# Fused attention with group norm: the twelve max units of a group, placed in six steps instead of eight

## The chip, the cores and the metric

One core of one Trainium2 chip runs the whole program. The metric is the device time of one execution in microseconds (us), as the median of several runs. Times in the profile come from one profiled execution.

## What is computed

The input `x` is 2 images of 64 x 48 tokens with 512 channels, so S = 3072 tokens an image. The layer is attention over a group-normed `x`, with a relative position bias, 8 heads of 64 channels, and a residual:

```python
qkv = x_flat @ w_qkv                                   # x_flat: group norm of x, as (b, s, 512)
attn = jnp.einsum('bhqd,bhkd->bhqk', q, k) * scale
attn = attn + _rel_bias(rel_row_tab, rel_col_tab, h, w)[None]
attn = jax.nn.softmax(attn, axis=-1)
out = jnp.einsum('bhqk,bhkd->bhqd', attn, v)
...
x = x + out @ w_out
```

All of it is float32; the two bias tables are scaled up by 64, so the maximum of each row has to be taken before the exponential.

## The kernel before

The program has three stages. The first normalises `x` and projects it to q, k and v (to about 455 us). The second is the attention over 16 pairs of image and head, called heads here (to about 3762 us). The third is the output projection. The change lies in the second alone.

**Groups and steps.** A head has NG = 6 groups of GQ = 512 queries, and a group has NP = 12 steps. In step s TensorE forms the scores of 256 keys against the 512 queries of the group (`score_pair`, lines 586 and 590, into two banks of PSUM), ScalarE takes their exponential into `pT` (`exp`, line 740), and one step later TensorE multiplies them by v (`products`, line 603). The exponential needs the maximum of each query's row beforehand. So while group g is at work, the maxima of group g + 1 are formed: NU = 12 **max units** a group, unit u for 128 queries (u // 3) and 1024 keys (u % 3). TensorE makes a rough score of the unit (`max_unit`, line 556, two matmuls on the two halves of the array's rows, into two banks), and VectorE adds the bias and takes the maximum in one pass out of PSUM (line 1015). After the third unit of a set of queries VectorE forms the negated maximum (line 1021). In step 11 TensorE turns the four of them into a row (`max_rows`, line 565), which ScalarE copies into `q_rows` (line 733) for the scores of the next group.

**Where the units stand.** The list `UNIT_STEP` names the step of each unit. From it comes `FILLS`, the order in which scores S and units M of a group fill PSUM, and their places: fill k takes slot k % 3 of three slots (`NSLOT`), each of two banks. A fill waits until the fill three places ahead of it has been drained (`drained`): a score by its exponential, a unit by VectorE's maximum. TensorE goes through a step in the order: fills of the step, then the products of the step before, then (in step 3) the row sums, line 611, or (in step 6) the broadcast of the inverse sums, line 618.

```python
FILLS = [f for s in range(NP) for f in [("S", s)] + [("M", u) for u in range(NU) if UNIT_STEP[u] == s]]
...
if s > 0:
    products(it, g, s - 1)
elif not (first and g == 0):
    products(*before(it, g), NP - 1)
```

**VectorE's order.** In each step VectorE first does what the step has besides units, then the step's units. Besides units it has: in step 1 `add_half` (line 1053: the two halves of the group's output out of PSUM, after which the bank may be written again, so `products(0)` waits for it through `o_summed`); in step 2 `merge` (lines 1042 and 1044: VectorE's and GpSimd's sums of the exponentials); in step 4 `inverse` (line 1048); in step 7 `output` (line 1061); in steps 3, 5, 7, 9 and 11 `add_pair` (line 1035: acc_d += pT of the step before); in steps 10 and 11 of five of the six groups `low_rows` (line 994). GpSimd adds the odd pairs (`add_pair`, line 847, in steps 4, 6, 8, 10 and step 0 of the next group), makes the diagonal of inverse sums (line 856, step 5), and builds tables ahead (the list `BUILDS`): a bias table ("E", line 810) in step 1 of each group and in step 8 of groups 0, 2 and 3, and a row table ("R", line 823) in step 6 of all groups but group 1.

**pT.** Four buffers hold the exponentials (PT = 4): `exp` of step s waits until step s - 4 has been multiplied and added (`pair_free`). The adds of steps 0 and 2 are one instruction, VectorE's `add_pair` in step 3, so `exp` of step 4 waits for it. In the prediction ad2, ad6 and ad8 are VectorE's add_pair of steps 2, 6 and 8, ap3 and ap7 GpSimd's of steps 3 and 7; E1 and E8 are the bias builds of steps 1 and 8, and R the row build of step 6.

Of the kernel before, what the change touches and what calls it, by code (L numbers as in the profile page):

```python
# [70 lines left out]

UNIT_STEP = [0, 1, 1, 3, 3, 4, 5, 6, 6, 8, 8, 9]
PT = 4

FILLS = [f for s in range(NP) for f in [("S", s)] + [("M", u) for u in range(NU) if UNIT_STEP[u] == s]]
NSLOT = 3
# [31 lines left out]
def attention_kernel(nc, xT, w_qkv, w_out, row_win, col_win, row_rows, col_rows, col_less, neg_lo,  # L110
                     onehots, ident_in, avg_in, outT):
    with ExitStack() as ctx:
# [181 lines left out]
        def after(it, g):  # L294
            return (it, g + 1) if g + 1 < NG else (it + 1, 0)
# [194 lines left out]
        def _(pe):  # L490
# [47 lines left out]
            def drained(it, g, fill, has_units):  # L538

                back, (kind, n) = user_before(FILLS.index(fill), lambda f: f[0] == "S" or has_units)  # L540
                G = it * NG + g - back
                if kind == "M":
                    wait(pe, unit_maxed, NU * (G + 1) + n + 1)
                else:
                    wait(pe, exp_done, NP * G + n + 1)
# [25 lines left out]
            def score_pair(it, g, s, slot):  # L571

                G = it * NG + g
                if s == 0:
                    pe.wait_ge(q_lo_in[g % 2], 16 * (NG // 2 * it + g // 2 + 1))
                    pe.wait_ge(max_row_set, G + 1)
                    pe.wait_ge(k_rows_in[g % 2], 16 * NQB * (NG // 2 * it + g // 2 + 1))
                    pe.wait_ge(k_rows_set, NQB * NCB * (G + 1))
                if g == 0 and s % (NP // NCB) == 0:
                    pe.wait_ge(k_st_in[s // (NP // NCB)], 16 * (it + 1))  # L580
                for h in range(2):
                    j = 2 * s + h
                    bank = ps_slot[slot][:, h, :]
                    for qb in range(NQB):
                        n = GQ // NQB
                        nc.tensor.matmul(  # L586
                            bank[:, qb * n:(qb + 1) * n], k_rows[0:KB, g % 2, qb, j * 128:(j + 1) * 128],
                            q_rows[0:KB, g % 2, qb * n:(qb + 1) * n], start=(qb == 0), stop=False,
                            skip_group_check=True)
                    mm = nc.tensor.matmul(bank, k_st[:, j * 128:(j + 1) * 128], q_hi[:, g % 3, :],  # L590
                                          start=False, stop=True, skip_group_check=True)
                mm.then_inc(pair_filled, 1)
# [36 lines left out]
            def head(it, first, last):  # L629
                for g in range(NG):  # L630
                    has_units = not (last and g == NG - 1)
                    for s in range(NP):
# [6 lines left out]
                        for kind, n in FILLS:  # L639
                            if kind == "S" and n == s:  # L640
                                drained(it, g, (kind, n), has_units)
                                score_pair(it, g, n, FILLS.index((kind, n)) % NSLOT)
                            elif kind == "M" and UNIT_STEP[n] == s and has_units:
                                drained(it, g, (kind, n), has_units)
# [252 lines left out]
        def _(dve):  # L897
# [100 lines left out]
            def max_unit(it, g, u):  # L998

                G, t, c = it * NG + g, u // NCB, u % NCB  # L1000
                U = NU * G + u
                tile = g * GT + t
                cb, a = tile // NA, tile % NA
                if isinstance(G, int) and G == 0 and t == 0:
                    dve.wait_ge(bias_ready, c + 1)
                elif g % 2 == 0 and u == 0:
                    dve.wait_ge(bias_ready, NCB * (NCB * it + cb + 1))


                dve.reg_add(unit_reg, unit_reg, 1)  # L1010
                dve.wait_ge(stats_step, 3)
                dve.wait_ge(unit_filled, unit_reg)
                row = (IMG_H - TR - TR * a) * CB
                slot = u % NSLOT if isinstance(U, int) and U < NU else FILLS.index(("M", u)) % NSLOT
                nc.vector.tensor_tensor_reduce(  # L1015
                    out=junk[:, c, :], in0=ps_slot[slot].rearrange("p a n -> p (a n)"),
                    in1=bias[:, cb, c, row:row + KU], scale=1.0, scalar=LOWEST,
                    op0=ALU.add, op1=ALU.max, accum_out=maxes[:, g % 2, t, c:c + 1]).then_inc(unit_maxed, 1)
                if c == NCB - 1:
                    dve.wait_ge(unit_maxed, U + 1)  # L1020
                    nc.vector.tensor_reduce(neg_max[:, g % 2, t:t + 1], maxes[:, g % 2, t, :], AX_X, ALU.max,
                                            negate=True).then_inc(max_ready, 1)
# [49 lines left out]
            def head(it, first, last):  # L1072
                for g in range(NG):
                    for s in range(NP):
# [11 lines left out]
                        if not (last and g == NG - 1):  # L1086
                            for u in range(NU):
                                if UNIT_STEP[u] == s:
                                    max_unit(*after(it, g), u)
# [97 lines left out]
```

## Time and profile before

| | us |
|---|---|
| median of 3 runs | 3927.79 (3927.34 to 3930.17) |
| the profiled execution | 3924.47 |
| its span in the profile | 3922.7 |
| TensorE matmul busy | 3670.3 (94%) |
| VectorE busy | 3000.8 (76%) |
| GpSimd busy | 2315.4 (59%) |
| ScalarE busy | 2180.8 (56%) |

The span runs from the first to the last instruction; the rest of the execution's own time lies around it. A matmul's end is modelled in the profile, so a busy TensorE is not one at its peak: the distance between the starts of two matmuls tells more than how long one took. Where a row says `[1.80 <-DVE neg_max L1021]`, the engine sat idle for 1.80 us before the instruction, and VectorE's neg_max of line 1021 ended that.

### The profile page before, as it was taken

What the parts mean: (1) busy time and instruction counts of PE and PEld (TensorE: products, weight loads), DVE (VectorE), ACT (ScalarE), POOL (GpSimd) and SP (SyncE); (2) the same over time, 40 slices, a digit from 0 to 9 for tenths busy, and PEclk for the clock granted to TensorE, in tenths of its full rate; (3) what the DMA queues carried; (4) which work ended last, traced back from release to release, by engine and by line L of the source; (5) the groups of instructions that cost most, each with busy time, mean ns of one, the idle gap of its engine ahead of it and who ended that gap; (6) DMA issues with size and microseconds to landing.
All of it is one profiled execution on the core that took longest, in us unless ns stands there. A gap on an engine that the chain in (4) does not pass through costs nothing.

```text
span 3922.7 us, 55435 instructions
## 1 busy us (share of the span) xinstructions
PE 3670.3 (94%) x17480; PEld 1990.6 (51%) x17480; DVE 3000.8 (76%) x4107; ACT 2180.8 (56%) x2180; POOL 2315.4 (59%) x1109
## 2 busy tenths in 40 slices
PE   4999689999999999999999999999999999999979
PEld 4888444444444444444444444444444444444457
DVE  6222378887988888888888888888888878888734
ACT  2222256666666666666666666666666666666621
POOL 0000357676767677777767667767676767676420
PEclk9999799999999999999999999999999999999989
DMA  6655723333342424242434343334333333334246
GB/s 222 164 160 162 186 45 81 92 79 84 72 92 63 108 65 108 63 96 60 106 68 104 68 99 71 86 70 96 77 79 92 81 88 71 87 70 100 62 152 246
DMA packets 222320, 390.12 MB, mean 99 GB/s; under 512 B 125408, under 2 KB 127712, under 8 KB 208736
## 3 DMA queue, kind: packets, MB, share of 16 engines
q1 hardware_dynamic: 222048, 386.54, 40.1%
q8 instruction: 165, 2.70, 0.3%
q14 instruction: 107, 0.88, 0.1%
HBM read 147.39 MB, written 88.08 MB: 60 GB/s over the span
## 4 chain that ended last, share of the span: by engine, by line
PE 78%; issue 10%; DVE 9%; ACT 1%; DMA 1%; DVEq 0%; SPq 0%; POOL 0%; POOLq 0%; ACTq 0%
PE ps L603 24%; PE ps L586 16%; PE ps L590 11%; PE ps L529 10%; PE ps L556 8%; DVE junk L1015 4%; PE ps L672 3%; PE ps L611 2%; PE ps L618 2%; DVE rows L994 2%; DVE acc_d L1035 2%; ACT pT L740 1%; PE ps L565 1%; DVE o_sum L1053 1%; DMA v_stage<-in_w_qkv 1%
## 5 line engine op out<-in xcount | busy, mean ns | idle before, releaser
L740 ACT ACTIVATE pT<-ps 128x1024 f32<-128x1024 f32 x1152 | 1180.2, 1024 | 1062.7 <-PE ps L590 1057.8
L1015 DVE CUSTOM_DVE_ANT_0 junk<-ps,bias 128x1024 bf16<-128x1024 f32 x1152 | 1376.7, 1220 | 429.8 <-PE ps L556 428.2
L847 POOL TENSOR_TENSOR acc_p<-acc_p,pT 128x1024 f32<-128x1024 f32 x384 | 1004.9, 2617 | 530.5 <-ACT pT L740 525.9
L603 PE MATMUL ps<-pT,v_sb 128*64 128x512 f32 x4608 | 1249.0, 620 | 4.6 <-DVE o_sum L1053 0.4
L586 PEld LDWEIGHTS ps<-q_rows,k_rows 127*128 127x128 f32 x4608 | 786.3, 190 | 871.4 <-issue 584.1
L586 PE MATMUL ps<-q_rows,k_rows 127*128 127x256 f32 x4608 | 1037.3, 307 | 35.8 <-issue 35.6
L590 PE MATMUL ps<-q_hi,k_st 128*128 128x512 f32 x2304 | 913.0, 396 | 0.0
L1035 DVE TENSOR_TENSOR acc_d<-acc_d,pT 128x1024 f32<-128x1024 f32 x384 | 613.9, 1599 | 34.1 <-ACT pT L740 29.1
L726 ACT ACTIVATE k_rows<-rows 64x1024 fp32r<-64x1024 f32 x576 | 607.6, 1055 | 30.5 <-DVE rows L994 16.4
L556 PE MATMUL ps<-k_mov,q_hi 64*128 64x512 f32 x2304 | 490.0, 470 | 57.4 <-DVE maxes L1015 40.8
L810 POOL TENSOR_TENSOR bias<-row_t,col_t 128x1920 bf16<-128x1920 f32 x144 | 536.5, 3727 | 4.8 <-DMA col_t<-in_col_win 4.5
L847 POOL TENSOR_TENSOR acc_p<-pT 128x1024 f32<-128x1024 f32 x96 | 240.5, 2505 | 431.3 <-ACT pT L740 431.3
L590 PEld LDWEIGHTS ps<-q_hi,k_st 128*128 128x128 f32 x2304 | 436.8, 190 | 0.0
L603 PEld LDWEIGHTS ps<-pT,v_sb 128*64 128x64 f32 x4608 | 228.8, 135 | 333.7 <-issue 295.7
L994 DVE SCALAR_TENSOR_TENSOR rows<-rows,neg_lo_t,rows_sum 64x896 fp32r<-64x896 f32 x156 | 316.6, 2031 | 13.7 <-ACT rows L752 9.7
L556 PEld LDWEIGHTS ps<-k_mov,q_hi 64*128 64x128 f32 x2304 | 191.4, 186 | 265.8 <-issue 200.9
L856 POOL TENSOR_SCALAR diag<-ident,inv_t 128x128 f32<-128x128 f32 x384 | 278.7, 744 | 34.3 <-DVE inv_t L1048 34.3
L803 POOL MEMSET ones<- 128x64 f32 x1 | 0.2, 152 | 448.5 <-DMA v_scratch<-v_stage 448.5
L823 POOL TENSOR_TENSOR rows_sum<-rrow_t,rcol_t 128x1792 f32<-128x1792 f32 x78 | 253.2, 3246 | 3.5 <-POOL rcol_t L831 2.3
L971 DVE SCALAR_TENSOR_TENSOR qk_stage<-ps,qk_stage 128x512 fp32r<-128x512 f32 x96 | 65.1, 690 | 147.4 <-ACT qk_stage L702 147.4
L529 PE MATMUL ps<-x_hi,w_hi 128*128 128x512 f32 x384 | 150.6, 392 | 8.2 <-DVE x_lo L960 7.9
L702 ACT ACTIVATE qk_stage<-ps 128x512 fp32r<-128x512 f32 x96 | 57.3, 597 | 178.3 <-PE ps L529 161.1
(74 smaller groups left out, 2749.1 us busy)
## 6 DMA issues: line engine op xcount, KB each, us to landing
k_rows<-k_mov SPq DMA_DIRECT2D x192, 768.0 KB, 9.2
q_scratch<-qk_stage SPq DMA_DIRECT2D x96, 256.0 KB, 3.8
k_scratch<-qk_stage SPq DMA_DIRECT2D x96, 256.0 KB, 3.2
q_hi<-q_scratch SPq DMA_DIRECT2D x192, 128.0 KB, 8.4
k_mov<-k_scratch SPq DMA_DIRECT2D x96, 256.0 KB, 4.9
k_st<-k_scratch SPq DMA_DIRECT2D x48, 512.0 KB, 4.1
x_sb<-in_xT SPq DMA_DIRECT2D x8, 1536.0 KB, 11.5
v_scratch<-v_stage SPq DMA_DIRECT2D x48, 256.0 KB, 2.6
```

The costliest lines, as they stand in the source:

```text
L529: mm = nc.tensor.matmul(bank, lhs, rhs, start=(k == 0), stop=(k == len(steps) - 1))
L556: mm = nc.tensor.matmul(ps_slot[slot][:, half, :], q_hi[side, g % 3, t * 128:(t + 1) * 128], k_mov[side, c * KU + half * 512:c * KU + (hal ...
L586: nc.tensor.matmul(bank[:, qb * n:(qb + 1) * n], k_rows[0:KB, g % 2, qb, j * 128:(j + 1) * 128], q_rows[0:KB, g % 2, qb * n:(qb + 1) * n], ...
L590: mm = nc.tensor.matmul(bank, k_st[:, j * 128:(j + 1) * 128], q_hi[:, g % 3, :], start=False, stop=True, skip_group_check=True)
L603: mm = nc.tensor.matmul(ps_o[h * D:(h + 1) * D, :], v_sb[:, 2 * s + h, :], pT[:, s % PT, h, :], start=(s == 0), stop=(s == NP - 1))
L726: nc.scalar.activation(k_rows[D:128, g % 2, qb, c * KU:(c + 1) * KU], rows[D:128, c - g // 2 + NCB - 1, first_row * CB:first_row * CB + KU ...
L740: nc.scalar.activation(pT[:, s % PT], ps_slot[slot], ACT.Exp).then_inc(exp_done, 1)
L810: nc.gpsimd.tensor_tensor(bias[:, cb, kb, :].rearrange("p (u j) -> p u j", j=CB), row_t[:].unsqueeze(2).to_broadcast([128, UR, CB]), col_t ...
L847: nc.gpsimd.tensor_tensor(acc_p[:], src, pT[:, s % PT], ALU.add).then_inc(pool_added, 1)
L994: nc.vector.scalar_tensor_tensor(out=r, in0=r.bitcast(F32), scalar=neg_lo_t[D:128], in1=sums[D:128, at], op0=ALU.mult, op1=ALU.add).then_i ...
L1015: nc.vector.tensor_tensor_reduce(out=junk[:, c, :], in0=ps_slot[slot].rearrange("p a n -> p (a n)"), in1=bias[:, cb, c, row:row + KU], sca ...
L1035: nc.vector.tensor_tensor(acc_d[:], src, pT[:, s % PT], ALU.add).then_inc(dve_added, 1)
```

## The change

Only the list of steps changes:

```diff
-UNIT_STEP = [0, 1, 1, 3, 3, 4, 5, 6, 6, 8, 8, 9]
+UNIT_STEP = [0, 0, 2, 2, 4, 4, 6, 6, 7, 7, 9, 9]
```

The order of the fills and their slots, which follow from it (S is a score, M a unit, the number behind the slash the slot):

```
before  S0/0 M0/1 S1/2 M1/0 M2/1 S2/2 S3/0 M3/1 M4/2 S4/0 M5/1 S5/2 M6/0 S6/1 M7/2 M8/0 S7/1 S8/2 M9/0 M10/1 S9/2 M11/0 S10/1 S11/2
now     S0/0 M0/1 M1/2 S1/0 S2/1 M2/2 M3/0 S3/1 S4/2 M4/0 M5/1 S5/2 S6/0 M6/1 M7/2 S7/0 M8/1 M9/2 S8/0 S9/1 M10/2 M11/0 S10/1 S11/2
```

The first place is TensorE at steps 0 and 1 of a group. L586 and L590 are the scores, L556 x2 is one unit, L556 x4 are two, L603 the products. Before:

```order
L590 MATMUL ps<-q_hi,k_st 128x512
L556 MATMUL ps<-k_mov,q_hi 128x512 x2
L603 MATMUL ps<-pT,v_sb 64x512 x2
L586 MATMUL ps<-q_rows,k_rows 128x256 x2
L590 MATMUL ps<-q_hi,k_st 128x512
L586 MATMUL ps<-q_rows,k_rows 128x256 x2
L590 MATMUL ps<-q_hi,k_st 128x512
L556 MATMUL ps<-k_mov,q_hi 128x512 x4
L603 MATMUL ps<-pT,v_sb 64x512 x2
```

Now:

```order
L590 MATMUL ps<-q_hi,k_st 128x512
L556 MATMUL ps<-k_mov,q_hi 128x512 x4
L603 MATMUL ps<-pT,v_sb 64x512 x2
L586 MATMUL ps<-q_rows,k_rows 128x256 x2
L590 MATMUL ps<-q_hi,k_st 128x512
L586 MATMUL ps<-q_rows,k_rows 128x256 x2
L590 MATMUL ps<-q_hi,k_st 128x512
L603 MATMUL ps<-pT,v_sb 64x512 x2
```

Unit 1 has moved from step 1 to step 0, unit 2 to step 2; the second L603 row, `products(0)`, now follows a step without a unit.

The second place is VectorE from `add_half` (L1053) to the add of steps 0 and 2 (L1035). An L1015 pair with L1010 is one unit. Before:

```order
L1053 TENSOR_TENSOR o_sum<-ps,o_sum 64x512
L1010 REGISTER_ALU
L1015 ISA junk,maxes<-ps,bias 128x1024
L1015 ISA maxes 128x1
L1010 REGISTER_ALU
L1015 ISA junk,maxes<-ps,bias 128x1024
L1015 ISA maxes 128x1
L1021 TENSOR_REDUCE neg_max<-maxes 128x1
L1042 TENSOR_TENSOR acc_d<-acc_d,acc_p 128x1024
L1044 TENSOR_TENSOR acc<-acc_d 128x512
L1035 TENSOR_TENSOR acc_d<-pT 128x1024
```

Now (ahead of the first row stand units 0 and 1, where before stood unit 0 alone):

```order
L1053 TENSOR_TENSOR o_sum<-ps,o_sum 64x512
L1042 TENSOR_TENSOR acc_d<-acc_d,acc_p 128x1024
L1044 TENSOR_TENSOR acc<-acc_d 128x512
L1010 REGISTER_ALU
L1015 ISA junk,maxes<-ps,bias 128x1024
L1015 ISA maxes 128x1
L1021 TENSOR_REDUCE neg_max<-maxes 128x1
L1010 REGISTER_ALU
L1015 ISA junk,maxes<-ps,bias 128x1024
L1015 ISA maxes 128x1
L1035 TENSOR_TENSOR acc_d<-pT 128x1024
```

Units 1 and 2 stood between add_half and the merge; now units 2 and 3 stand between the merge and the add.

The third place is VectorE from ad8 (L1035) to the last negated maximum (L1021). Before:

```order
L1035 TENSOR_TENSOR acc_d<-acc_d,pT 128x1024
L1010 REGISTER_ALU
L1015 ISA junk,maxes<-ps,bias 128x1024
L1015 ISA maxes 128x1
L1021 TENSOR_REDUCE neg_max<-maxes 128x1
```

Now:

```order
L1035 TENSOR_TENSOR acc_d<-acc_d,pT 128x1024
L1010 REGISTER_ALU
L1015 ISA junk,maxes<-ps,bias 128x1024
L1015 ISA maxes 128x1
L1010 REGISTER_ALU
L1015 ISA junk,maxes<-ps,bias 128x1024
L1015 ISA maxes 128x1
L1021 TENSOR_REDUCE neg_max<-maxes 128x1
```

Unit 10, which stood ahead of ad8, now stands behind it.

## Rows read from the trace of the kernel before

**Rows 1.** Page, part 1: busy time, share of the span, instructions.
```profile
PE 3670.3 (94%) x17480; PEld 1990.6 (51%) x17480; DVE 3000.8 (76%) x4107; ACT 2180.8 (56%) x2180; POOL 2315.4 (59%) x1109
```

**Rows 2.** Waits of TensorE from 500 to 3762 us: total, times, longest.
```profile
PE ps L565 <- DVE neg_max L1021: 67.9, 46, 2.2
```

**Rows 3.** Timeline of TensorE: max_rows at the end of seven groups (start, duration).
```profile
2131.87 0.33 PE L565 MATMUL ps<-ident_r,neg_max 128*128 128x128 f32 x1
...
2167.69 0.33 PE L565 MATMUL ps<-ident_r,neg_max 128*128 128x128 f32 x1 [1.29 <-DVE neg_max L1021]
...
2201.12 0.33 PE L565 MATMUL ps<-ident_r,neg_max 128*128 128x128 f32 x1
...
2235.26 0.33 PE L565 MATMUL ps<-ident_r,neg_max 128*128 128x128 f32 x1 [1.80 <-DVE neg_max L1021]
...
2270.04 0.33 PE L565 MATMUL ps<-ident_r,neg_max 128*128 128x128 f32 x1 [1.27 <-DVE neg_max L1021]
...
2303.47 0.33 PE L565 MATMUL ps<-ident_r,neg_max 128*128 128x128 f32 x1
...
2335.73 0.33 PE L565 MATMUL ps<-ident_r,neg_max 128*128 128x128 f32 x1
```

**Rows 4.** Timeline of TensorE, steps 0 to 3 of group 2 of head 8.
```profile
2203.72 0.50 PE L586 MATMUL ps<-q_rows,k_rows 127*128 127x256 f32 x2
...
2204.84 0.50 PE L556 MATMUL ps<-k_mov,q_hi 64*128 64x512 f32 x2
...
2206.28 0.51 PE L586 MATMUL ps<-q_rows,k_rows 127*128 127x256 f32 x2
...
2209.09 0.50 PE L586 MATMUL ps<-q_rows,k_rows 127*128 127x256 f32 x2
...
2211.24 0.51 PE L586 MATMUL ps<-q_rows,k_rows 127*128 127x256 f32 x2
```

**Rows 5.** Timeline of VectorE, the same group.
```profile
2205.50 1.23 DVE L1015 CUSTOM_DVE_ANT_0 junk<-ps,bias 128x1024 bf16<-128x1024 f32 x1 [2.91 <-PE ps L556]
...
2207.03 0.68 DVE L1053 TENSOR_TENSOR o_sum<-ps,o_sum 64x512 f32<-64x512 f32 x1 [0.30 <-ACT o_sum L746]
2208.07 1.23 DVE L1015 CUSTOM_DVE_ANT_0 junk<-ps,bias 128x1024 bf16<-128x1024 f32 x1 [0.36 <-PE ps L556]
...
2209.22 1.22 DVE L1015 CUSTOM_DVE_ANT_0 junk<-ps,bias 128x1024 bf16<-128x1024 f32 x1
...
2210.66 1.23 DVE L1042 TENSOR_TENSOR acc_d<-acc_d,acc_p 128x1024 f32<-128x1024 f32 x1
...
2212.72 1.23 DVE L1035 TENSOR_TENSOR acc_d<-pT 128x1024 f32<-128x1024 f32 x1
...
2229.96 3.92 DVE L1035 TENSOR_TENSOR acc_d<-acc_d,pT 128x1024 f32<-128x1024 f32 x1
```

**Rows 6.** Timeline of GpSimd, the same group: E1, ap3, R, E8.
```profile
2206.33 3.47 POOL L810 TENSOR_TENSOR bias<-row_t,col_t 128x1920 bf16<-128x1920 f32 x1
2213.58 2.59 POOL L847 TENSOR_TENSOR acc_p<-pT 128x1024 f32<-128x1024 f32 x1 [3.78 <-ACT pT L740]
...
2222.81 3.24 POOL L823 TENSOR_TENSOR rows_sum<-rrow_t,rcol_t 128x1792 f32<-128x1792 f32 x1 [0.17 <-POOL rcol_t L831]
...
2229.32 3.47 POOL L810 TENSOR_TENSOR bias<-row_t,col_t 128x1920 bf16<-128x1920 f32 x1
```

**Rows 7.** Timeline of TensorE: unit 2 in step 1 of the next group.
```profile
2242.79 0.50 PE L556 MATMUL ps<-k_mov,q_hi 64*128 64x512 f32 x2 [0.74 <-DVE maxes L1015]
```

**Rows 8.** TensorE after a wait; that window's busy times, granted clock third from last.
```profile
907.28 0.64 PE L586 MATMUL ps<-q_rows,k_rows 127*128 127x256 f32 x2 [2.26 <-issue]
...
907.50:910.90 3.40, 3.40 (x12) 1.67 (x11) 0.82 (x1) 1.02 (x1) 3.40 (x2) 0.50 0.00 0
```

**Rows 9.** Page, part 5: the exponential; busy us, mean ns of one, idle before.
```profile
L740 ACT ACTIVATE pT<-ps 128x1024 f32<-128x1024 f32 x1152 | 1180.2, 1024 | 1062.7 <-PE ps L590 1057.8
```

**Rows 10.** Page, part 6: loads of k_mov; count, KB each, us to landing.
```profile
k_mov<-k_scratch SPq DMA_DIRECT2D x96, 256.0 KB, 4.9
```

## The prediction

> **What bounds the kernel now.** I read the busy shares first, then the waits of TensorE, then one head group by group. TensorE is busy 94% of the span and VectorE 76% [rows 1], so TensorE sets the pace, and the others count where it waits for them. In the attention it waits longest, 67.9 us, for the last negated maximum ahead of max_rows [rows 2]. The starts of max_rows mark the groups of a head [rows 3]: groups 0 to 5 last 35.82, 33.43, 34.14, 34.78, 33.43 and 32.26 us. Group 5 has no wait, so 32.26 us is TensorE's own work. The others show what ends last. In groups 0, 2 and 3, in which GpSimd has the build E8, max_rows waits. In groups 1, 3 and 4 unit 2 waits for VectorE in step 1 [rows 7], which comes late from the low_rows of the group before; with products(0) behind it this costs 33.43 - 32.26 = 1.2 us. Group 0 also holds an "issue" wait of some 2.2 us at its first scores, where the loop over heads turns [rows 8]; I leave it as it is. Without it groups 0, 2 and 3 are 33.6 + 34.1 + 34.8 = 102.5 us and the other three 99.1.
>
> **What the pairs save.** From scores to scores a step with one unit takes 2206.28 - 2203.72 = 2.56 us, with two 2.81, with none 2.15 [rows 4]. One unit alone costs 0.41 and two together 0.66. Four alone and four twos are 4.28 us a group, six twos 3.96: TensorE's work falls by 0.32 to **31.9 us**. Over 95 groups with units that is 30 us, if nothing waits.
>
> **Step 1: products(0).** Times now count from the first scores of the group (2203.72 in the rows). Unit 0 is issued at 1.12 and VectorE starts on it at 1.78; two units in a row start 1.15 apart; add_half takes 0.68 [rows 4, 5]. With units 0 and 1 ahead of it, add_half starts at 1.78 + 2 x 1.15 = 4.08, and products(0) may start at 4.76. TensorE is there at 2.81 (step 0 with two units) + 1.13 (scores) = 3.94. So it waits **0.82 us in every group**, however early VectorE comes. Before, one unit stood there and add_half was done at 3.99, while unit 2 was still to be issued. This replaces the three waits of 1.2 us a head by six of 0.82, and it is more than the 0.32 saved.
>
> Where the trace has VectorE draining last, a unit sooner in PSUM is worth nothing [rows 7]; in group 5, which waits for nothing, it would be worth its 0.32 us [rows 3]. The Trainium skill, "TensorEngine Tiling (Array Packing)", section "Performance Considerations", says that packing speeds up TensorE but not the emptying of PSUM; by that rule alone the 30 us would come to nothing and the sum would stand at no gain, and the trace agrees for the late places only.
>
> **Steps 9 to 11: max_rows.** Ad8 takes 3.92 us where an add alone takes 1.23, and ends 1.09 us after E8 does, 2233.88 against 2232.79 [rows 5, 6]: it stands still while GpSimd's build runs. Unit 11 and its negated maximum come after it, and max_rows starts 2.47 us after the end of E8 [rows 3]. Now units 10 and 11 both stand behind ad8: 2.47 + 1.15 = 3.62 us. When does E8 end? GpSimd works from ap3 to E8 nearly without a pause, and ap3 follows the scores of step 3. These began at 2.56 + 2.81 + 2.15 = 7.52, and ap3 at 9.86 [rows 4, 6]. Now they begin at 2.81 + 2.15 + 0.82 + 2.81 = 8.59, so the chain starts 1.07 later and E8 ends at 29.07 + 1.07 = 30.14. Max_rows comes at 33.76, and the next first scores 2.60 after it (2201.12 to 2203.72), at 36.4. Groups 0, 2 and 3 take 109.1 us for 102.5: **+6.6 us a head**.
>
> **Groups 1, 4 and 5** take 31.9 + 0.8 = 32.7 us each, 98.1 for 99.1. In 4 and 5 the build R holds up ad6 in the same way; it ends at 22.33 + 1.07 = 23.4, ad6 at 24.5, unit 8 at 25.7, and unit 9 after that. The scores of step 9 and unit 10 take their slots, and TensorE asks for the first at about 25. I take 0.6 us in each, between 0 and 1.2. Together +0.2 us a head.
>
> **Step 3: ad2.** Before, the merge came after E1 (2210.66 against 2209.80), and ad2, at 9.00, was ahead of ap3 at 9.86 [rows 5, 6]. Now the merge is due at 4.7, while E1 runs (2.6 to 6.1), and must stand still as ad8 does: it ends at 7.2, its second half near 7.9, then come unit 2 with its negated maximum (1.44) and unit 3 (1.15). Ad2 asks at 10.5, ap3 at 9.86 + 1.07 = 10.93. Half a microsecond of lateness, such as low_rows brings, turns the order. Then ad2 waits for ap3 and ends near 14.5. The exponential of step 4 needs it, and takes 1.02 us [rows 9]: 15.5. The scores of step 5 take its slot and ask at about 14.3 (8.59 + 2.15 + 2.81, and 0.7 for the row sums, a third of what 32.26 leaves over the twelve steps), so they wait 1.2 us. Bounds: nothing, or 1.2 in groups 1, 4 and 5 and half of it in the other three, where the wait for max_rows hides a part: 5.4 a head. I take a third, **1.8**, since the order of the rows is nearer to ad2 ahead.
>
> The Trainium skill, "SBUF — State Buffer", section "Who interferes with whom", has the rule that whichever of the two engines issues first keeps the shared port for its whole instruction and the other is blocked. By it step 3 would cost either nothing or the full 1.2 us, never a share, and with nothing in all groups the sum would be 27 us lower; ad8's 3.92 us agrees with the rule.
>
> **The sum.** 6.6 + 0.2 + 1.8 = 8.6 us a head, 129 us over 15 heads. The last head builds tables in groups 0 and 1 alone: 2.8 us in group 0 and 0.5 in each of four others, 5 us. 3924.5 (the profiled execution) + 134 = 4058.5, and the median of the runs stands 3.3 us above that execution: **4062 us**, 3.4% slower.
>
> After a wait of 2.26 us the granted clock was 0.50 (1.2 of 2.4 GHz) for a window of 3.4 us, and from the scores at 907.28 on TensorE lost about 1.5 us by it [rows 8]; after the wait of 1.80 us its steps kept their lengths. The new waits for max_rows are some 2.5 us, in 46 groups. Bounds: nothing, or 46 x 1.5 = 69 us. I take nothing, as for 1.80, since a slowed step also lets VectorE catch up before the next wait, and keep the 69 for the range.
>
> **Moved at no cost.** SP reloads the second third of k_mov when unit 10 is filled, now in step 9 instead of 8, and unit 1 needs it in step 0 instead of 1. Some 7 us lie between, over two transfers that take 4.9 to land [rows 10]. If the second landed at 10 us, 15 groups would wait 3 us: 45 us, inside the range.
>
> **Rivals.**
> - *Ad8 gets ahead of E8 (faster).* E8 starts 3.27 us after R ends, now at 26.7. Ad8 asks after ad6, unit 8 and unit 9: 24.5 + 1.44 + 1.15 = 27.1. Were VectorE 0.4 us earlier, ad8 would end at 28.3, units 10 and 11 by 31, and max_rows would not wait: groups 0, 2 and 3 take 33.3 us, -2.6 a head, with +0.2 in the others -2.4 x 15 = -36: 3892 us. For: 0.4 us is little. Against: both follow the end of R, and before E8 was 0.64 ahead [rows 5, 6].
> - *Only the saving shows (faster).* If some slack hid all waits alike: 3928 - 30 = 3898 us. Against: the 0.82 us come from durations that are the same in all groups.
> - *The waits replace each other.* If E8 ended no later than before, groups 0, 2 and 3 would take 35.3 us, +3.4, and ad2 never lost: 3928 + 15 x 3.6 + 5 = 3987 us.
> - *Ad2 loses everywhere and the clock falls each time.* 12.2 a head and the 69 us: 3928 + 183 + 5 + 69 = 4185 us.
>
> **Chances.** Forecast 0.70, waits replaced 0.10, ad2 and clock 0.10, ad8 ahead 0.07, only the saving 0.03. A measurement of this kernel can tell 0.2% (8 us) from no change; ad8 ahead in one group of the three would end near that. So faster 0.09, same 0.03, slower 0.88. The range runs from the replaced waits to the forecast with its 69 us of clock: 3985 to 4130 us.
>
> **What would show it.** Right: products(0) idle 0.8 us in each group, released by o_sum of L1053; max_rows waiting 2.5 us or more in groups 0, 2 and 3, ad8 near 4 us ahead of two units; the merge past 2 us where it was 1.23; steps of 2.81 and 2.15 us alone. Wrong: groups of 31.9 us, max_rows without waits, or ad8 at 1.23 us.

## The result and the profile after

The changed kernel takes **4061.82 us** (median of five runs, 4058.17 to 4068.3) against 3927.79 for the kernel before, run on the same chip (five runs, 3924.43 to 3930.17). The ratio is 1.0345, with a 95% interval of 1.033 to 1.0359: slower by 134 us. The forecast was 4062 us. The sum is right, but three of its terms are wrong and cancel, as the experiments show below.

The page of the kernel after, part 1 and two groups of part 5 (busy us, mean ns of one, idle before):

```profile
PE 3704.8 (91%) x17480; PEld 2009.8 (49%) x17480; DVE 3043.0 (75%) x4107; ACT 2180.3 (54%) x2180; POOL 2338.5 (58%) x1109
...
L1042 DVE TENSOR_TENSOR acc_d<-acc_d,acc_p 128x1024 f32<-128x1024 f32 x96 | 189.7, 1976 | 0.0
...
L994 DVE SCALAR_TENSOR_TENSOR rows<-rows,neg_lo_t,rows_sum 64x896 fp32r<-64x896 f32 x156 | 183.7, 1178 | 8.8 <-ACT rows L752 3.9
```

No count of instructions changed on any engine [rows 1]. TensorE (PE) lost three points of its share, so the time came as idle time, and its busy time rose although the pairs should have lowered it: part of its work ran slower. The merge of L1042 now takes 1976 ns in the mean.

The waits of TensorE from 500 to 3850 us in the kernel after (total, times, longest):

```profile
PE ps L565 <- DVE neg_max L1021: 125.4, 46, 2.8
PE ps L603 <- DVE o_sum L1053: 67.5, 85, 0.8
...
PE ps L556 <- DVE maxes L1015: 7.5, 32, 0.3
PE ps L586 <- DVE maxes L1015: 7.1, 20, 2.5
PE ps L586 <- ACT pT L740: 2.1, 2, 1.1
```

The 46 waits for max_rows went from 67.9 us [rows 2] to 125.4, and products(0) of L603 has a wait of 0.8 us in 85 places, where the kernel before has one of 0.4 in all.

The starts of max_rows in head 8 of the kernel after, which answer to [rows 3] (start, duration, idle before):

```profile
2206.07 0.33 PE L565 MATMUL ps<-ident_r,neg_max 128*128 128x128 f32 x1
...
2244.20 0.33 PE L565 MATMUL ps<-ident_r,neg_max 128*128 128x128 f32 x1 [2.72 <-DVE neg_max L1021]
...
2278.52 0.33 PE L565 MATMUL ps<-ident_r,neg_max 128*128 128x128 f32 x1
...
2314.71 0.48 PE L565 MATMUL ps<-ident_r,neg_max 128*128 128x128 f32 x1 [2.71 <-DVE neg_max L1021]
...
2353.29 0.33 PE L565 MATMUL ps<-ident_r,neg_max 128*128 128x128 f32 x1 [2.72 <-DVE neg_max L1021]
...
2386.74 0.33 PE L565 MATMUL ps<-ident_r,neg_max 128*128 128x128 f32 x1
```

Groups 0, 2 and 3 still end in the wait, each 2.7 us. The groups last 38.1, 34.3, 36.2, 38.6, 33.5 and 33.0 us (the last up to the max_rows at 2419.74). Two of these lengths aren't explained by waits: group 1 is 34.32 us here and 32.75 in head 2, group 3 is 38.58 here and 36.25 in head 12, with the same waits of 2.7 and 0.80 us in both. It is the clock (experiment 4).

TensorE in group 2 of head 8 of the kernel after, which answers to [rows 4]:

```profile
2281.11 0.51 PE L586 MATMUL ps<-q_rows,k_rows 127*128 127x256 f32 x2
...
2283.91 0.50 PE L586 MATMUL ps<-q_rows,k_rows 127*128 127x256 f32 x2
...
2285.92 1.08 PE L603 MATMUL ps<-pT,v_sb 128*64 128x512 f32 x4 [0.80 <-DVE o_sum L1053]
2286.93 0.50 PE L586 MATMUL ps<-q_rows,k_rows 127*128 127x256 f32 x2
...
2289.73 0.50 PE L586 MATMUL ps<-q_rows,k_rows 127*128 127x256 f32 x2
```

Step 0 takes 2.80 us from scores to scores, and step 2 the same, as a step with two units should. Step 1 has no unit and should take 2.15; it takes 3.02, and 0.80 of the 0.87 more is the wait of products(0).

VectorE and then GpSimd in the same group, which answer to [rows 5, 6]:

```profile
2285.18 0.68 DVE L1053 TENSOR_TENSOR o_sum<-ps,o_sum 64x512 f32<-64x512 f32 x1
2285.79 2.48 DVE L1042 TENSOR_TENSOR acc_d<-acc_d,acc_p 128x1024 f32<-128x1024 f32 x1
...
2291.53 1.22 DVE L1035 TENSOR_TENSOR acc_d<-pT 128x1024 f32<-128x1024 f32 x1
...
2307.97 4.20 DVE L1035 TENSOR_TENSOR acc_d<-acc_d,pT 128x1024 f32<-128x1024 f32 x1
2312.10 1.21 DVE L1015 CUSTOM_DVE_ANT_0 junk<-ps,bias 128x1024 bf16<-128x1024 f32 x1
...
2313.24 1.21 DVE L1015 CUSTOM_DVE_ANT_0 junk<-ps,bias 128x1024 bf16<-128x1024 f32 x1
```

```profile
2283.73 3.46 POOL L810 TENSOR_TENSOR bias<-row_t,col_t 128x1920 bf16<-128x1920 f32 x1
2292.08 2.92 POOL L847 TENSOR_TENSOR acc_p<-pT 128x1024 f32<-128x1024 f32 x1 [4.90 <-ACT pT L740]
...
2307.64 3.45 POOL L810 TENSOR_TENSOR bias<-row_t,col_t 128x1920 bf16<-128x1920 f32 x1
```

The merge starts while E1 runs (2283.73 to 2287.19) and ends 1.08 us after it. Ad8 does the same at E8 (2307.64 to 2311.09): it asks at 2307.97, a third of a microsecond too late, and ends at 2312.17; units 10 and 11 stand behind it, one after the other, and max_rows behind both. Ad2 at 2291.53 is ahead of ap3 at 2292.08 and takes its plain 1.22 us.

### The profile page after: what moved, and what is told of

Its sections match the earlier page's. It is cut to its first block, busy times and chain, and to the rows that moved or that the text cites. A ratio compares the mean times of both kernels' runs of the same rounds, so it can differ in the third digit from the quotient of the medians.

```text
span 4063.2 us, 55435 instructions
## 1 busy us (share of the span) xinstructions
PE 3704.8 (91%) x17480; PEld 2009.8 (49%) x17480; DVE 3043.0 (75%) x4107; ACT 2180.3 (54%) x2180; POOL 2338.5 (58%) x1109
## 3 DMA queue, kind: packets, MB, share of 16 engines
q1 hardware_dynamic: 222048, 386.54, 38.6%
## 4 chain that ended last, share of the span: by engine, by line
PE 69%; issue 15%; DVE 13%; ACT 1%; DMA 1%; DVEq 1%; POOL 1%; SPq 0%; POOLq 0%; ACTq 0%
PE ps L603 20%; PE ps L586 14%; PE ps L590 10%; PE ps L529 10%; DVE junk L1015 8%; PE ps L556 7%; PE ps L672 3%; PE ps L611 2%; DVE acc_d L1035 2%; PE ps L565 2%; DVE o_sum L1053 1%; PE ps L618 1%; DVE maxes L1015 1%; ACT pT L740 1%; DMA v_stage<-in_w_qkv 0%
## 5 line engine op out<-in xcount | busy, mean ns | idle before, releaser
L1015 DVE CUSTOM_DVE_ANT_0 junk<-ps,bias 128x1024 bf16<-128x1024 f32 x1152 | 1377.4, 1221 | 538.9 <-PE ps L556 528.6
L847 POOL TENSOR_TENSOR acc_p<-acc_p,pT 128x1024 f32<-128x1024 f32 x384 | 1077.1, 2805 | 553.1 <-ACT pT L740 553.0
L603 PE MATMUL ps<-pT,v_sb 128*64 128x512 f32 x4608 | 1281.5, 635 | 67.9 <-DVE o_sum L1053 67.5
L586 PEld LDWEIGHTS ps<-q_rows,k_rows 127*128 127x128 f32 x4608 | 811.3, 196 | 913.8 <-ACT pT L740 382.3
L586 PE MATMUL ps<-q_rows,k_rows 127*128 127x256 f32 x4608 | 1061.7, 313 | 43.9 <-issue 33.6
L590 PE MATMUL ps<-q_hi,k_st 128*128 128x512 f32 x2304 | 930.8, 404 | 0.0
L1035 DVE TENSOR_TENSOR acc_d<-acc_d,pT 128x1024 f32<-128x1024 f32 x384 | 721.4, 1879 | 37.0 <-ACT pT L740 32.0
L847 POOL TENSOR_TENSOR acc_p<-pT 128x1024 f32<-128x1024 f32 x96 | 276.5, 2880 | 553.8 <-ACT pT L740 553.8
L810 POOL TENSOR_TENSOR bias<-row_t,col_t 128x1920 bf16<-128x1920 f32 x144 | 499.4, 3470 | 4.7 <-DMA col_t<-in_col_win 4.4
L556 PE MATMUL ps<-k_mov,q_hi 64*128 64x512 f32 x2304 | 430.1, 451 | 35.5 <-DVE maxes L1015 17.8
L590 PEld LDWEIGHTS ps<-q_hi,k_st 128*128 128x128 f32 x2304 | 448.8, 195 | 0.0
L603 PEld LDWEIGHTS ps<-pT,v_sb 128*64 128x64 f32 x4608 | 231.6, 137 | 431.6 <-issue 332.0
L556 PEld LDWEIGHTS ps<-k_mov,q_hi 64*128 64x128 f32 x2304 | 174.8, 187 | 190.3 <-issue 138.7
L856 POOL TENSOR_SCALAR diag<-ident,inv_t 128x128 f32<-128x128 f32 x384 | 234.9, 630 | 6.9 <-DVE inv_t L1048 6.9
L565 PE MATMUL ps<-ident_r,neg_max 128*128 128x128 f32 x384 | 68.6, 305 | 136.8 <-DVE neg_max L1021 136.8
L994 DVE SCALAR_TENSOR_TENSOR rows<-rows,neg_lo_t,rows_sum 64x896 fp32r<-64x896 f32 x156 | 183.7, 1178 | 8.8 <-ACT rows L752 3.9
L1042 DVE TENSOR_TENSOR acc_d<-acc_d,acc_p 128x1024 f32<-128x1024 f32 x96 | 189.7, 1976 | 0.0
```

The costliest lines, as they stand in the source:

```text
L556: mm = nc.tensor.matmul(ps_slot[slot][:, half, :], q_hi[side, g % 3, t * 128:(t + 1) * 128], k_mov[side, c * KU + half * 512:c * KU + (hal ...
L586: nc.tensor.matmul(bank[:, qb * n:(qb + 1) * n], k_rows[0:KB, g % 2, qb, j * 128:(j + 1) * 128], q_rows[0:KB, g % 2, qb * n:(qb + 1) * n], ...
L603: mm = nc.tensor.matmul(ps_o[h * D:(h + 1) * D, :], v_sb[:, 2 * s + h, :], pT[:, s % PT, h, :], start=(s == 0), stop=(s == NP - 1))
L810: nc.gpsimd.tensor_tensor(bias[:, cb, kb, :].rearrange("p (u j) -> p u j", j=CB), row_t[:].unsqueeze(2).to_broadcast([128, UR, CB]), col_t ...
L847: nc.gpsimd.tensor_tensor(acc_p[:], src, pT[:, s % PT], ALU.add).then_inc(pool_added, 1)
L1015: nc.vector.tensor_tensor_reduce(out=junk[:, c, :], in0=ps_slot[slot].rearrange("p a n -> p (a n)"), in1=bias[:, cb, c, row:row + KU], sca ...
```

## The experiments

Every kernel was timed against the kernel before on the same chip; the ratio is to that, with its 95% interval. "After" is the changed kernel, "before" the other.

**1 and 2. Both lists without the build E8.** The build of step 8 writes the first 16 of its 1920 columns only, so the maxima of a group are taken over stale bias values in the rest. Everything else stays.

```diff
-                            build_bias(it + what[-1], what[1], what[2])
+                            build_bias(it + what[-1], what[1], what[2], s == 8 and not (first and g == 0))
```

The fourth argument cuts the instruction to the columns 0 to 15.

> The changed list, with the bias build of step 8 cut to 16 of its 1920 columns (all but the first, in group 0 of the first head, which fills the table); the maxima are then taken with stale bias values there. Theory (ad8 stands still behind E8, and units 10 and 11 behind ad8): max_rows no longer waits in groups 0, 2 and 3, which fall from 36.2 to about 32.8 us, the half-clock windows behind those waits go, and products(0) still waits 0.8 us in every group: about 3905 us. Rival (VectorE is simply too late by step 9, whatever GpSimd does): max_rows still waits over 1.5 us there, and the time stays above 4000 us.

> The kernel before with the same builds cut. Theory: its max_rows waits of 1.3 to 1.9 us in groups 0, 2 and 3 go, and some of the waits of unit 2: about 3815 us, so that 80 to 90 us remain between the two lists even without E8, and these are the wait of products(0). Rival (E8 is the whole of what the change costs): both lists end within 20 us of each other, or the changed one is the faster by its 30 us of pairs.

Measured: the after list 3871.99 us (ratio 0.9851, 0.9835 to 0.9868), the before list 3804.7 us (0.9684, 0.967 to 0.97). Waits of TensorE of the after list without E8:

```profile
PE ps L603 <- DVE o_sum L1060: 69.1, 90, 0.8
PE ps L556 <- DVE maxes L1022: 11.5, 57, 0.3
PE ps L565 <- DVE neg_max L1028: 2.8, 1, 2.8
```

Its ad8 in group 2 of head 8 (L1042 is the add_pair of this kernel):

```profile
2206.32 1.22 DVE L1042 TENSOR_TENSOR acc_d<-acc_d,pT 128x1024 f32<-128x1024 f32 x1
```

In both lists the waits for max_rows are gone but for one, in the first group, whose build is left whole (2.8 us here, 2.2 in the before list). So it is the build that they hang on, by way of ad8, which takes 1.22 us here where it took 4.20. Both times lie below the expected ones, by 33 and by 10 us. The after list gains 190 us by the cut, the before list 123. The 67 us that still lie between them are less than expected. They are not all of one sign: products(0) waits 69.1 us and the slots 11.5, and against them stands what the pairs save.

**3. Unit 1 back in step 1.** Only the pair of step 0 is undone.

```diff
-UNIT_STEP = [0, 0, 2, 2, 4, 4, 6, 6, 7, 7, 9, 9]
+UNIT_STEP = [0, 1, 2, 2, 4, 4, 6, 6, 7, 7, 9, 9]
```

> The changed list with unit 1 alone moved back to step 1. Theory: products(0) waits for add_half no more (under 0.1 us), TensorE's own work rises by 0.16 us a group, and groups 1, 4 and 5 fall by some 0.6 us; groups 0, 2 and 3 hang on E8 and fall by at most 0.8 with the chain on GpSimd: 10 to 30 us faster than the changed kernel, 4030 to 4050 us. Rival (the 0.8 us is paid in every group): 60 us faster, about 4000 us.

Measured: 4056.68 us (4036.48 to 4061.37; ratio 1.0308, 1.0277 to 1.034), about that of the changed kernel and above both expectations. Two waits of TensorE in this kernel, then VectorE and GpSimd in step 3 of group 1 of head 8:

```profile
PE ps L565 <- DVE neg_max L1021: 125.5, 46, 2.8
PE ps L586 <- ACT pT L740: 41.2, 38, 1.2
```

```profile
2252.67 2.78 DVE L1035 TENSOR_TENSOR acc_d<-pT 128x1024 f32<-128x1024 f32 x1
...
2251.99 2.38 POOL L847 TENSOR_TENSOR acc_p<-pT 128x1024 f32<-128x1024 f32 x1 [3.65 <-ACT pT L740]
```

The wait of products(0) is gone from the list, as it should be, but the time is not: 41.2 us came back at the scores of step 5, and the mean granted clock fell from 0.966 to 0.960. Without the wait of products(0) the scores of step 3 come sooner, and with them ap3; VectorE drains unit 1 after add_half, so ad2 asks later. The order turns: ad2 asks 0.68 us after ap3 has started, takes 2.78 us and ends 1.08 after it. The exponential of step 4 waits for it, and the scores of step 5 wait 1.07 us for the exponential, in 38 places. So the wait that I had charged to the change belongs to this variant: the 0.8 us of products(0) hold ap3 back just enough. The 1.2 us that I had worked out for it was near, its place was not.

**4. TensorE kept busy in the wait for max_rows.** Eight matmuls whose result nobody reads fill the wait in groups 0, 2 and 3.

```diff
+                            if g in (0, 2, 3) and not (last and g > 0):
+                                for _ in range(8):
+                                    nc.tensor.matmul(ps_x, ident_r[:], q_hi[:, g % 3, :], start=True, stop=True)
```

> The changed kernel with eight matmuls of 128x512 whose result is not used, ahead of max_rows in groups 0, 2 and 3 (some 1.9 us of TensorE, inside its wait of 2.7 us). Theory (the long waits let the clock fall, and that costs 1.5 us each time): the granted clock stays full behind max_rows, max_rows starts when it did, and the time falls by 40 to 60 us, to about 4015 us, though TensorE has more to do. Rival (a slow clock there is hidden, since VectorE is late anyway): within 10 us of the changed kernel, or slower.

Measured: 4008.84 us (ratio 1.0199, 1.0182 to 1.0216): **53 us less than the changed kernel, with more work**. The mean granted clock over the span is 0.986, where the kernel after has 0.966 and the kernel before 0.985. Windows around the max_rows at the end of group 2 of head 8, the kernel after first (2.71 us of wait, then the work behind it), then this one (granted clock third from last, 1.00 is 2.4 GHz and 0.50 is 1.2 GHz):

```profile
2311.00:2314.70 3.70, 1.00 (x4) 0.12 (x4) 3.63 (x7) 1.02 (x1) 3.37 (x2) 0.94 0.00 0
2314.90:2318.20 3.30, 3.30 (x12) 2.43 (x14) 3.24 (x3) 1.11 (x2) 0.00 (x0) 0.50 0.00 0
```

```profile
2311.50:2314.90 3.40, 2.75 (x12) 1.42 (x8) 3.33 (x7) 0.76 (x1) 3.15 (x1) 1.00 0.00 0
2315.00:2318.20 3.20, 3.20 (x18) 2.05 (x19) 3.14 (x3) 1.61 (x2) 0.41 (x1) 1.00 0.08 15
```

After the idle wait TensorE does 12 matmul records in 3.3 us at 1.2 GHz, after the filled one 18 in 3.2 us at 2.4. What remains of the wait behind the eight matmuls is 0.68 us, so they end before they could delay anything. Right behind none of its waits is the clock low now; in the changed kernel it is right behind 37 of them, in the kernel before behind 3. Groups 1, 3 and 4, which follow the waits, are shorter by 1.31, 1.44 and 0.75 us in the mean (table below), 1.17 for each wait.

One group of this kernel goes the other way, and it shows something else. In group 0 of the last head ad6 (L1038 here) asks while the build R runs, to 3664.82, and ends only behind two more instructions of GpSimd, an add and then E8; the scores wait for the unit behind it:

```profile
3662.93 8.71 DVE L1038 TENSOR_TENSOR acc_d<-acc_d,pT 128x1024 f32<-128x1024 f32 x1
...
3667.09 3.47 POOL L813 TENSOR_TENSOR bias<-row_t,col_t 128x1920 bf16<-128x1920 f32 x1
...
3672.84 0.79 PE L586 MATMUL ps<-q_rows,k_rows 127*128 127x256 f32 x2 [5.91 <-DVE maxes L1018]
```

That group takes 43.47 us, where the changed kernel takes 36.20. So in these two profiled executions the clock is worth more than the 53 us between the medians.

**5. Ad8 behind the units.** In step 9 VectorE takes units 10 and 11 before ad8.

```diff
-                        if s >= 3 and s % 2 == 1:
+                        if s >= 3 and s % 2 == 1 and s != 9:
...
+                        if s == 9:
+                            add_pair(it, g, s - 1)
```

> The changed kernel with VectorE's ad8 moved behind units 10 and 11 of step 9. Theory of waits alone: units 10 and 11 are drained when they are filled, max_rows waits no longer, and without the waits and the half-clock windows behind them the time falls by 3 x 2.7 us a head and some 50 us: about 3890 us. Theory of the port (whichever of VectorE and GpSimd is first keeps it for a whole instruction): ad8, low_rows and the add of step 10 now each meet a GpSimd instruction (E8, then ap9, ap11 and E1), VectorE reaches units 0 and 1 of the next group some 6 us late, and products(0) waits for add_half in place of max_rows: groups 0, 2 and 3 over 36 us, the time 4100 to 4260 us.

Measured: 4336.9 us (ratio 1.1038, 1.1019 to 1.1056). Max_rows waits no longer, but the time went to products(0) of the next group. Its waits, then VectorE, GpSimd and TensorE in the group after a group 0:

```profile
PE ps L603 <- DVE o_sum L1053: 399.4, 84, 7.8
```

```profile
2381.00 3.16 DVE L1035 TENSOR_TENSOR acc_d<-acc_d,pT 128x1024 f32<-128x1024 f32 x1
...
2385.38 3.29 DVE L1035 TENSOR_TENSOR acc_d<-acc_d,pT 128x1024 f32<-128x1024 f32 x1
2388.70 4.22 DVE L994 SCALAR_TENSOR_TENSOR rows<-rows,neg_lo_t,rows_sum 64x896 fp32r<-64x896 f32 x1
2392.95 1.23 DVE L1015 CUSTOM_DVE_ANT_0 junk<-ps,bias 128x1024 bf16<-128x1024 f32 x1
...
2387.55 4.42 POOL L810 TENSOR_TENSOR bias<-row_t,col_t 128x1920 bf16<-128x1920 f32 x1
...
2395.98 1.12 PE L603 MATMUL ps<-pT,v_sb 128*64 128x512 f32 x2 [7.81 <-DVE o_sum L1053]
```

Three instructions in turn stand still behind GpSimd's: the two adds behind its adds, low_rows behind E1 of the next group (1.15 us alone). Unit 0 comes at 2392.95, add_half after it, and TensorE stands 7.8 us. The mean granted clock is 0.935. The direction was expected, the size was not: I had not followed the order past max_rows.

**6. Another list.** The pairs stand where VectorE is free, with single units where one of its adds meets GpSimd.

```diff
-UNIT_STEP = [0, 0, 2, 2, 4, 4, 6, 6, 7, 7, 9, 9]
+UNIT_STEP = [1, 1, 3, 3, 5, 5, 6, 6, 7, 8, 8, 9]
```

> Another list, [1,1,3,3,5,5,6,6,7,8,8,9]: five pairs and two alone, with add_half and the merge ahead of units 0 and 1, ad2 ahead of units 2 and 3, and one unit alone behind ad8. If the three mechanisms found (add_half behind a unit pair, two units behind ad8, the order of ad2 and ap3) are what costs, max_rows waits under 1 us in groups 0, 2 and 3, products(0) under 0.5, the other groups take 32.1 to 32.5 us: about 3855 us, faster than both. Rival (pairs ask too much of VectorE wherever they stand): 3930 us or more.

Measured: 3860.47 us against 3928.39 (ratio 0.9823, 0.9807 to 0.9839), 68 us faster than the kernel before. Its waits:

```profile
PE ps L565 <- DVE neg_max L1021: 32.4, 46, 0.8
PE ps L603 <- DVE o_sum L1053: 18.4, 47, 0.4
```

The wait for max_rows is at most 0.8 us, a third of what the changed kernel has. It has five pairs; so pairs as such do not cost, their places do. Which of the moved units brought how much of the 68 us, this one run doesn't tell.

**7. Add_half between units 0 and 1.** VectorE does add_half after unit 0, before unit 1; the last group alone keeps its old place.

```diff
-                            if s == ADD_STEP:
+                            if s == ADD_STEP and last and g == NG - 1:
...
+                                    if u == 1 and not (first and g == 0):
+                                        add_half(*before(it, g))
```

> The changed kernel with add_half between units 0 and 1 on VectorE. Theory: the wait of products(0) falls from 0.80 to about 0.3 us, since add_half now waits for ScalarE's half; ad2 stands as before against ap3 or comes in behind it and then costs 1.1 us at the scores of step 5: 4040 to 4065 us. Rival (the wait of products(0) is a loss by itself): 0.5 x 95 = 45 us faster, 4015 us.

Measured: 4039.49 us (ratio 1.0285, 1.0268 to 1.0303), just below the expected span. Products(0) waits 0.28 us instead of 0.80, but 35 of the waits of 1.2 us behind the exponential came back (36.2 us), as in experiment 3: 42 us of one wait were taken away, 34 of another put in. The time fell by more than these 8 us, by 22; the mean granted clock is 0.973 in its profile, where the changed kernel has 0.966.

**8. Unit 10 alone, in the list before.** Units 10 and 11 together in step 9, nothing else.

```diff
-UNIT_STEP = [0, 1, 1, 3, 3, 4, 5, 6, 6, 8, 8, 9]
+UNIT_STEP = [0, 1, 1, 3, 3, 4, 5, 6, 6, 8, 9, 9]
```

> The list of before with only unit 10 moved from step 8 to step 9, so that two units stand behind ad8. Theory of the wait alone: max_rows comes 1.15 us later after E8 in groups 0, 2 and 3, some 45 us and more half-clock windows: about 3990 us. Theory with the port's order: with one unit less ahead of it, ad8 asks 1.15 us earlier, which is ahead of E8 in at least one of the three groups (before, E8 was first by 0.64 us); that group falls to 32.3 us with ad8 at 1.23, the others grow by some 0.6: 3915 to 3960 us.

Measured: 3974.1 us (ratio 1.0113, 1.0096 to 1.013), between the two expectations. VectorE's ad8, then GpSimd's add and E8, in group 2 of head 8:

```profile
2257.11 1.64 DVE L1035 TENSOR_TENSOR acc_d<-acc_d,pT 128x1024 f32<-128x1024 f32 x1
...
2254.46 3.21 POOL L847 TENSOR_TENSOR acc_p<-acc_p,pT 128x1024 f32<-128x1024 f32 x1
2257.63 4.45 POOL L810 TENSOR_TENSOR bias<-row_t,col_t 128x1920 bf16<-128x1920 f32 x1
```

Here ad8 asks 0.5 us before E8 is issued, while GpSimd's add runs, and ends 1.08 us after that add. It takes 1.64 us, E8 stretches from 3.46 to 4.45, and the group has no wait at its end and takes 32.28 us. Groups 0 and 3 have ad8 behind E8 and wait 2.4 us. This is the rival "ad8 gets ahead of E8" seen in one group of three: half a microsecond decides it. The gain does not last: GpSimd is later now, VectorE's next add takes 3.29 us and its low_rows 3.15, and unit 2 of group 3 waits, with the clock at 1.2 GHz behind it:

```profile
2270.85 0.50 PE L556 MATMUL ps<-k_mov,q_hi 64*128 64x512 f32 x2 [2.37 <-DVE maxes L1015]
```

Group 3 takes 39.14 us in the mean, 4.3 more than before, its own later max_rows included, where group 2 gained 1.9.

**9. Unit 1 alone, in the list before.** Units 0 and 1 together in step 0, nothing else.

```diff
-UNIT_STEP = [0, 1, 1, 3, 3, 4, 5, 6, 6, 8, 8, 9]
+UNIT_STEP = [0, 0, 1, 3, 3, 4, 5, 6, 6, 8, 8, 9]
```

> The list of before with only unit 1 moved from step 1 to step 0, so that units 0 and 1 stand ahead of add_half and unit 2 keeps step 1. TensorE's own work stays at 32.3 us (one pair more, one less). Theory: products(0) waits in every group, by 0.4 us in group 5 and group 2 and over 1 us in groups 1, 3 and 4, where low_rows makes VectorE late, with nothing given back by max_rows: groups 1 and 4 at 34.5, group 5 at 32.7, the time 3970 to 4000 us. Rival (the cost of the change lies at max_rows alone): within 10 us of the kernel before.

Measured: 4051.98 us (ratio 1.032, 1.0302 to 1.0337), 50 to 80 us above the expectation, though the single waits have the expected sizes. TensorE early in group 4 of head 7, and two windows of it (granted clock third from last):

```profile
2132.50 0.50 PE L556 MATMUL ps<-k_mov,q_hi 64*128 64x512 f32 x2 [0.94 <-DVE maxes L1015]
...
2134.24 1.97 PE L603 MATMUL ps<-pT,v_sb 128*64 128x512 f32 x4 [1.24 <-DVE o_sum L1053]
```

```profile
2132.50:2134.20 1.70, 0.50 (x2) 0.18 (x2) 1.70 (x4) 0.12 (x1) 1.70 (x1) 1.00 1.05 202
2134.30:2137.60 3.30, 3.30 (x10) 1.60 (x10) 3.10 (x5) 0.00 (x0) 0.20 (x1) 0.50 0.80 194
```

Unit 2 waits 0.94 us, products(0) 1.24 right after it, with 0.50 us of work between, and then the clock is at 1.2 GHz: the products take 1.97 us where 1.08 is usual. The clock falls at this place in group 4 of all 15 heads before the last. The mean clock of this kernel is 0.965.

## Why it came out as forecast, point by point

The table has the mean length of the six groups over 15 heads, from the starts of max_rows. The kernel with the filled waits stands for the change without its clock.

```
group             0      1      2      3      4      5    sum
before          36.75  33.46  34.14  34.84  33.43  32.27  204.9
waits filled    38.19  32.76  36.18  36.24  33.45  33.03  209.9
after           38.40  34.07  36.19  37.68  34.20  33.35  213.9
```

The profiled executions of after and before are 4063.2 and 3922.7 us long, 140.5 us apart, 6 more than the medians. Without the clock the change costs 5.0 us a head, 74 us over the 15 heads. The kernel after is another 4.0 a head longer, 61 us. Of these 56 are the clock: 52 in groups 1, 3 and 4, behind the waits, and 3 or 4 in the others. The remaining 5 are in group 5 of the first head alone, where ad6 was passed over as in experiment 4: it took 5.30 us, the scores waited 2.5 us, and the clock fell. The last head adds 4.9 and the rest of the span 0.8.

- **The pairs save 0.32 us a group: held.** A group that has only the wait of products(0) takes 32.75 us, and 32.75 - 0.80 = 31.95; forecast were 31.9.
- **Products(0) waits 0.82 us in every group: held, but for groups 0.** It is 0.80, in 84 of the 95 groups, and it goes and comes with the unit that stands ahead of add_half (0.28 with add_half between the two, none with unit 1 in step 1). The other eleven are groups 0, at the turn of the loop over heads.
- **Max_rows behind two units behind ad8 behind E8: held, its size too large.** Waits of 2.7 us and groups of 36.2 us, forecast 36.4; without E8 the waits are gone. But I took group 0 of head 8, 35.82 us, for group 0 of all heads [rows 3]. The mean of before is 36.75, since in 9 of the 15 heads part of group 0 already ran at 1.2 GHz, as in [rows 8]; that is 0.93 us. So the term "+6.6 us a head" was 4.9 (1.44 + 2.04 + 1.40): 26 us too much over 15 heads, 20 of them in group 0.
- **Groups 1, 4 and 5 together +0.2 us a head: held.** 32.76 + 33.45 + 33.03 is 99.24 against 99.16. The shares differ: 33.45 and 33.03 for the 33.3 forecast in each.
- **Ad2 against ap3, 1.8 us a head: failed.** It costs nothing but 2 waits, 2.1 us in all. I had the merge and its late end right (2.48 us in the rows), but set ad2 only 0.4 us ahead of ap3 and let low_rows take that margin. Low_rows got shorter, from 2031 to 1178 ns in the mean, and ad2 stayed 0.55 us ahead in the rows. That the one kept the other is my reading; no run tests it alone. 27 us too much.
- **The clock, taken at nothing: failed.** I had argued from the wait of 1.80 us that the steps keep their lengths; the new waits are 2.7, and the row at hand with 2.26 us [rows 8] was the nearer one. It showed 1.5 us for each; measured are 1.17 behind each wait, and 56 us in all, of the 69 of the bound. That a slowed TensorE lets VectorE catch up paid little of this back.
- **The reload of k_mov at no cost: held.** No wait for it is in the list.

The misses are +26 and +27 us against -56 for the clock and -5 for that one group, so the forecast met the time by chance: 4058.5 us were forecast for the profiled execution, and 4065.0 came, while the median of 4061.82 happens to lie 3 us below it, where I had put it 3.3 above. Either kind of miss alone would have put the forecast 53 to 61 us off, which the range of 77 us down and 68 up would still have held. Of the rivals, "the waits replace each other" would have needed E8 to end no later; it ends 29.98 us after the first scores of the group, 0.91 later than before. "Ad8 ahead of E8" was 0.33 us away in the rows of group 2, and experiment 8 shows it in one group, with a wait in the next in place of its gain. Of "ad2 loses everywhere and the clock falls each time" the second half came, in most places.

VectorE's ad8 takes 4.20 us behind E8, and in experiment 8 E8 takes 4.45 behind ad8. The Trainium skill, "SBUF — State Buffer", section "Who interferes with whom", says that the ports which VectorE and GpSimd share are an exclusive lock, and that the order of issue decides which of the two is blocked. The rows agree in both directions. By that rule the ad2 step had to cost all or nothing in a group, and it cost nothing in all but two places; my share of a third was no outcome of it. Two held adds differ from the rule, the 8.71 us of experiment 4 and the 5.30 us in the first head: GpSimd instructions that were issued later went ahead of them.

What stays open: why the 2.7 us waits are followed by the low clock in most places but not all (group 3 in 14 of 15 heads, group 1 in 12 of 16, group 4 in 11 of 15), and why the same wait of 1.80 us ahead of group 3 is followed by it in 2 of 15 heads of the kernel before and in 12 of 15 in experiment 9. Why the two held adds were passed over is open, too. In experiment 3 the time ranges over 25 us; the fastest run has a mean clock of 0.967 and the others 0.960 or 0.961, so it goes with the clock.

## What to carry to other kernels

A unit that is moved earlier on the filling engine also moves earlier in the draining engine's order, and everything that stands behind it there comes later: count what waits behind the moved piece (here add_half, then the merge, then the last negated maximum) before counting what the move saves. Look for the instruction that can be held by another engine, and keep the pairs away from the place right behind it; the list of experiment 6 does so and is 68 us faster than the kernel before. And take the length of a stage as a mean over all its repetitions, and the price of idle time on TensorE with that of the clock behind it.

## What the runs showed of the hardware

- Adding work to TensorE made the kernel faster. Eight matmuls in each of the 46 waits of 2.7 us kept the granted clock at 2.4 GHz behind all of them, and the time fell by 53 us.
- The clock also fell after two short waits in a row: 0.94 and 1.24 us, with 0.50 us of work between, were followed by 3.3 us at 1.2 GHz (experiment 9). In the kernel before, waits of 1.3 to 2.2 us for max_rows were followed by it in 3 of 46 places.
- An add of VectorE that is held by GpSimd ends 1.1 us after the GpSimd instruction does, about its own length alone, and as a rule gets in ahead of the next instruction of GpSimd: in experiment 8 E8 stretched from 3.46 to 4.45 us for it. In two places of the eleven traces it did not, and took 5.30 and 8.71 us. In experiment 3 an ad2 that asked 0.68 us behind ap3 became a wait of 1.07 us on TensorE.
